# Two scalars in one pass: scaling the squared queries in a graph layer's rows' stage

## The diff under test

The single-column product of the two factors is no longer made, and the pass over the 256 squared queries takes both factors as its two scalars. The semaphore of the steps counts two instead of three per tile. The second hunk changes the value with which a key buffer is filled in `sum_edges`, which is called only in a branch for edges that are not sorted as usual; the trace has no instruction of that line.

```diff
                     dve.wait_ge(nq_root, t + 1)
                     v.tensor_scalar(fq[0:rows(t), b:b + 1], nq[0:rows(t), b:b + 1], 1e-12, None, ALU.max).then_inc(fq_step, 1)
-                    dve.wait_ge(fq_step, 3 * t + 1)
+                    dve.wait_ge(fq_step, 2 * t + 1)
                     v.reciprocal(fq[0:rows(t), b:b + 1], fq[0:rows(t), b:b + 1]).then_inc(fq_step, 1)
-                    dve.wait_ge(fq_step, 3 * t + 2)
-                    v.tensor_tensor(fq[0:rows(t), b:b + 1], fq[0:rows(t), b:b + 1], rqk[0:rows(t), b, 0:1], ALU.mult).then_inc(fq_step, 1)
-                    dve.wait_ge(fq_step, 3 * t + 3)
-                    v.tensor_scalar(qk2[0:rows(t), b, 0:C], qk2[0:rows(t), b, 0:C], fq[0:rows(t), b:b + 1], None,
-                                    ALU.mult).then_inc(q2f_ready, 1)
+                    dve.wait_ge(fq_step, 2 * t + 2)
+                    v.tensor_scalar(qk2[0:rows(t), b, 0:C], qk2[0:rows(t), b, 0:C], fq[0:rows(t), b:b + 1],
+                                    rqk[0:rows(t), b, 0:1], ALU.mult, ALU.mult).then_inc(q2f_ready, 1)
...
-                    nc.vector.memset(key_lo[:, :], 0.0).then_inc(e_wide, 1)
+                    nc.vector.memset(key_lo[:, :], -1.0).then_inc(e_wide, 1)
```

## What the kernel has to compute

```python
xn = _layernorm(x, axis=-1)                       # x is 6250 x 256, float32
x = x + gnn(xn, edge_index, ...) + mix(xn[None], ...)[0]
x = x + ffn(_layernorm(x)[None], ...)[0]
# in mix:
q, k, v = split(x @ W_qkv + b_qkv)                # N x 256 each
q = q - mean(q); k = k - mean(k)
q2 = q * q; k2 = k * k
q2s = sum(q2, axis=channels); k2s = sum(k2, axis=channels)
k2 = l2_normalize(k2 / (k2s + 1e-7), axis=rows)
q2 = l2_normalize(q2 / (q2s + 1e-7), axis=channels)   # x / max(norm, 1e-12)
t2 = q2 @ (k2.T @ v) / sqrt(N)
out = (v + t2) @ W_out + b_out
```

## The kernel as it stood

| what | value |
|---|---|
| time, median of 3 runs | 2010.76 us (2009.63 to 2011.68) |
| the profiled execution's own time | 2019.06 us |
| its span | 2017.1 us |
| TensorE matmuls, whole span | 1894.1 us busy, 94% |
| VectorE / ScalarE / GpSimd, whole span | 1185.0 / 852.7 / 300.0 us busy |
| 150 to 180 us: TensorE, VectorE busy | 26.45, 25.68 of 30 us, TensorE clock 0.89 |
| 240 to 270 us: TensorE, VectorE busy | 30.00, 27.60 of 30 us, TensorE clock 1.00 |

### Profiler output for the unedited kernel

One profiled execution on the slowest core, in us unless ns is written; L12 is line 12 of the kernel. 1 busy time (PEld: TensorE's weight loads), 2 busy tenths in 40 slices (PEclk: granted clock), 3 DMA queues, 4 the chain that ended last, 5 costly groups with the idle time before them and its releaser, 6 DMA issues. The chain is left out here.

```text
span 2017.1 us, 45282 instructions
## 1 busy us (share of the span) xinstructions
PE 1894.1 (94%) x18843; PEld 1415.6 (70%) x18843; DVE 1185.0 (59%) x2748; ACT 852.7 (42%) x1970; POOL 300.0 (15%) x417
## 2 busy tenths in 40 slices
PE   3598989999999999999979999999999999999598
PEld 3254555555555555555559999999999999998476
DVE  6788887666666666666605555555555555555322
ACT  1577765665656665666602222222222222222100
POOL 3133110000000000000021111111111111111033
PEclk7698999999999999999989999999999999999599
DMA  3133322223232222223254444444444444442087
GB/s 97 51 108 94 93 74 104 121 97 129 97 129 97 122 104 109 117 97 129 96 187 142 144 144 144 144 140 144 143 143 143 144 143 143 142 142 78 13 269 241
DMA packets 92702, 252.13 MB, mean 125 GB/s; under 512 B 14143, under 2 KB 59347, under 8 KB 79939
## 3 DMA queue, kind: packets, MB, share of 16 engines
q1 hardware_dynamic: 69225, 218.83, 30.4%
q10 hardware_dynamic: 21096, 25.65, 3.6%
q0 software_dynamic: 2176, 4.75, 0.9%
HBM read 131.99 MB, written 118.02 MB: 124 GB/s over the span
## 5 line engine op out<-in xcount | busy, mean ns | idle before, releaser
L1392 PE MATMUL ps<-hs,at 128*128 128x512 f16 x2401 | 669.8, 379 | 0.3 <-POOL at L1209 0.3
L1611 PE MATMUL ps<-at,big 128*128 128x128 f16 x9604 | 576.8, 219 | 7.0 <-DMA at<-at_scratch 7.0
L1611 PEld LDWEIGHTS ps<-at,big 128*128 128x128 f16 x9604 | 555.7, 98 | 34.6 <-issue 8.4
L1448 ACT CAST at<-ps 128x392 f16<-128x392 f32 x784 | 375.0, 486 | 289.5 <-PE ps L1353 274.1
L1353 PE MATMUL ps<-big 128*128 128x98 f16 x3136 | 471.6, 208 | 8.1 <-DVE big L1293 8.1
L1353 PEld LDWEIGHTS ps<-big 128*128 128x128 f16 x3136 | 297.8, 98 | 142.6 <-DVE big L1293 9.7
L1392 PEld LDWEIGHTS ps<-hs,at 128*128 128x128 f16 x2401 | 230.1, 97 | 149.0 <-issue 1.8
L1293 DVE TENSOR_TENSOR big<-iota_lo,key_lo 128x1024 f16<-128x1024 f16 x392 | 268.2, 684 | 0.0
L1293 DVE TENSOR_TENSOR big<-iota_hi,key_hi 128x784 f16<-128x784 f16 x392 | 218.9, 559 | 1.1 <-PE ps L1353 1.0
L1725 DVE SCALAR_TENSOR_TENSOR big<-ps,small,blogb 128x512 f32<-128x512 f32 x49 | 36.8, 751 | 231.0 <-PE ps L1647 231.0
L1828 POOL TENSOR_TENSOR key_lo<-key_lo,big 128x512 f32<-128x512 f32 (+1 forms) x49 | 61.9, 1264 | 706.4 <-ACT big L1786 706.4
(11 more groups left out here) (281 smaller groups left out, 2298.0 us busy)
## 6 DMA issues: line engine op xcount, KB each, us to landing
at_scratch<-at SPq DMA_DIRECT2D x49, 1568.0 KB, 5.2
at<-at_scratch SPq DMA_DIRECT2D x49, 1568.0 KB, 6.9
xT_scratch<-big SPq DMA_DIRECT2D x98, 128.0 KB, 2.0
big<-xT_scratch SPq DMA_DIRECT2D x49, 256.0 KB, 3.3
wT_scratch<-big ACTq DMA_DIRECT2D x49, 256.0 KB, 2.0
hs<-wT_scratch SPq DMA_DIRECT2D x49, 256.0 KB, 3.4
big<-in_x_dram SPq DMA_DIRECT2D x96, 128.0 KB, 2.4
x_scratch<-big ACTq DMA_DIRECT2D x48, 128.0 KB, 1.7
```

The costliest lines, as they stand in the source:

```text
L1392: mm = te.matmul(ps[:, 2 + b, :], lhsT=at[:, b, k * P:(k + 1) * P], rhs=hs[:, k, :], start=(k == 0), stop=(k == T - 1))
L1448: a.copy(to.rearrange("p k (i j) -> p k i j", j=WIN), ps[:, BANKS[m % len(BANKS)], 0:UW * KC].rearrange("p (i k j) -> p k i j", i=UW, j=WI ...
L1611: mm = te.matmul(ps[:, b, c * NT:(c + 1) * NT], lhsT=hs2[:, k, h * C + c * P:h * C + (c + 1) * P], rhs=at[:, b, k * P:(k + 1) * P], start= ...
```

## On the chip

The kernel needs nearly the same time, 0.36% less.

The changed kernel takes 2004.22 us (median of 7 runs, 2000.85 to 2006.24) against 2011.14 us before (median of 7, 2009.63 to 2016.32). The ratio is 0.9964 with a 95% interval of 0.9951 to 0.9978: it is faster by 7.2 us, by 4.4 to 9.9 us with the interval.

A forecast was written before the change was run, and what follows sets the result against it. VectorE was taken to pace the rows' stage where key parts are made, some 28 of 49 tiles, TensorE the plain tiles. 32 tiles at 0.14 to 0.24 us, less about 1.5 us, gave 4.5 us off: 2006.3 us, range 2002.3 to 2010.3.

The forecast's parts named there:

- 32 tiles would each save 0.14 to 0.24 us: Rows' stage, VectorE's queue: product gone, scaling takes two scalars; 4.5 to 7.7 us saved in all.
- less 1.5 us: Rows' stage: about 1.5 us taken off because TensorE takes the lead over again in parts of some groups.
- the waiting in the product's mean: Rest of the product's 303 ns, waiting beside GpSimd's addition; half of that 0.10 us a tile was counted.
- the sum's lower bound of 0.14 us: Per tile in the rows' stage: what is left of the product's 0.20 us after the two-scalar scaling's cost.
- the waiting beside GpSimd's addition: It may fall on VectorE's scaling instead, which already took 0.74 us beside such an addition.
- the clock of 0.89 in the key tiles: TensorE's granted clock, 1.00 after the key tiles; shifted waits might bring it another drop.
- the three waits of VectorE for TensorE: Key tiles of the rows' stage: the only times VectorE waited for TensorE there, 7.3 us in all.
- The way to the other side: Scaling meets GpSimd's addition more often, TensorE's clock drops again: 0.2 us more in 28 tiles, 2016 us; slower by over 0.2%: 0.06.

The follow-up runs named there:

- the repeats: The kernel before and the changed kernel, each run again with no edit: 2010.57 us (ratio 0.9997) and 2003.7 us (ratio 0.9967).

## Looking back

### Why the time fell by 7 us, and where the forecast fell short

**The main cause.** Where edge keys are made beside the rows, VectorE's queue sets the pace (28 of 30 us busy in the changed kernel). The product of single columns held the queue in every tile, 0.20 us undisturbed. With the product put back and everything else as in the changed kernel, the time was that of before (2011.39 against 2011.27 us, ratio 1.0001). With a second product added it was 7.6 us more by the ratio. So the gain of 7.2 us belongs to the pass that left. It came in two parts, of similar size by the estimates below.

**The part in VectorE's queue, 3 to 4 us.** The forecast said that 32 tiles would each save 0.14 to 0.24 us, less 1.5 us, together 4.5 us. A group of four key tiles takes 17.01 us with the change and mostly 17.39 to 17.58 us without it, where TensorE's clock did not fall: 0.10 to 0.14 us a tile. VectorE's pass that opens the next stage starts at 278.5 us, against 282.3 us with the product kept and 281.3 us with the old queue and six small spare matmuls put into TensorE's longest wait, all without clock falls in the key groups: 2.8 to 3.8 us. The mechanism was right and the size slightly too large. The mis-sized term is the waiting in the product's mean, 0.10 us a tile, half of which was counted as saved: the saving lies at or under the sum's lower bound of 0.14 us.

**Where the product's 300 ns went.** The forecast said that the waiting beside GpSimd's addition might fall on the scaling. It did, and fully: product and scaling together took 752 ns in the mean, and the scaling alone takes 720 ns. The second scalar is not what made it long: with two scalars and the product kept it took 454 ns. The scalings shown beside GpSimd's addition end 0.14 to 0.15 us after it, and so does the one that by the records starts 0.05 us before the addition (181.40 against 181.45 us) and takes 0.93 us. What makes the pass end so late is not shown. With GpSimd's addition cut to one column, the scaling took 418 ns in the changed kernel, and the kernel before became 12.8 us faster, with no clock fall left in the key groups of its trace. So this meeting was dearer than the pass that the change removed.

**The part in TensorE's clock, 3 to 4 us, which the forecast did not have.** It read the clock of 0.89 in the key tiles only as a way for the time to rise, and counted the three waits of VectorE for TensorE, 7.3 us in all, only as the few moments in which TensorE leads. Those three waits were the falls themselves: each ends some 6 us behind the first slow matmuls of a fall of TensorE's clock (124.6, 162.4 and 200.1 us), and in the changed kernel all three are gone. In the two traces of before, and in the one with a second product, TensorE's granted clock fell from 1.00 to 0.50 in three, two and three of the seven key groups, each time after a wait of 1.5 to 1.9 us for VectorE, and seven of the eight falls made a group 2.6 to 3.2 us longer. In neither trace of the changed kernel did it fall in a key group. When six small spare matmuls were put into that wait in the kernel before, the longest wait was 0.6 us, no fall was left in the trace, a group stayed at 17.39 to 17.52 us, and the time fell to 2007.15 us (ratio 0.9979, 0.9964 to 0.9994, which is 4.2 us). The 3 us or so from there to the changed kernel are the queue's part again.

What decides a fall is not shown. The wait's length alone is not it: one fall came after a wait of 1.49 us, while the changed kernel waits 1.49 to 1.51 us in twelve groups of its two traces without one, and with the product kept one trace had waits of 1.8 to 1.9 us and no fall. Seven of the eight groups with a fall also have a second, short wait of TensorE, for the scaling, of 0.17 to 0.64 us, and the twelve groups of the changed kernel have none; but the nine groups without a fall in the two traces of before have it too, of 0.25 to 0.45 us. Whether its absence has to do with the clock was not tested. In the traces shown here a fall in the key groups came only after a wait for the normalized rows, of 1.49 to 1.88 us.

**The way to the other side** did not come. The forecast priced a longer scaling and more clock falls at 2016 us. The longer scaling came, at 720 ns in the mean, but in place of the product's waiting and not on top of it; the falls went away instead.

**The range** of 2002.3 to 2010.3 us held the 2004.22 us, which lies 2.1 us under the forecast 2006.3 us. That distance is the missing clock part, less the excess in the queue's part. So the nearness of the two numbers is in part luck: two errors of opposite sign stand against each other, and the queue's part alone would have given about 2007 to 2008 us.

**What stays open.** Moving the maximum out of VectorE shortened a key group by another 0.27 us, yet the kernel was no faster (2004.11 us). Its trace shows a later rise of the clock at the start of the stage, worth 2.3 us there. The first trace of before has such a late rise too and the second has not, so it is not peculiar to this kernel, but one trace does not say how often each kernel has it.

### What to carry to other kernels

Count a pass of single columns by what its start-to-start step holds in the queue (0.20 us here), not by its mean duration (300 ns here), which may hold waiting that only moves to the next pass, as it did here (the scaling went from 452 to 720 ns). Where a queue makes TensorE wait once in a while, look at the clock behind each wait in more than one trace: filling the wait gained 4.2 us here by the ratio, against 2.8 to 3.8 us for the work in the queue. Where VectorE waits for TensorE in a stage that VectorE paces, look for such a fall just ahead, as the three of before had it (7.3 us in all). Before removing passes beside GpSimd, see which ones grow when they meet it (the scaling took 0.41 us alone and 0.69 to 0.93 us beside the addition): holding GpSimd's addition back until VectorE was at other passes gained 5 us on top of the change (1998.52 us), and together with the maximum moved into ScalarE's root it gave 1996.39 us.

### What the runs showed of the hardware

- A VectorE pass of 256 float32 elements with one scalar took 0.35 us and with two 0.41 us; in the first trace of the changed kernel the 38 passes that started from 0.06 us before to 0.30 us after the start of GpSimd's addition took 0.59 to 0.94 us and ended 0.14 to 0.16 us after it, and three that started 0.63 to 0.70 us after its start took 0.41 us.
- With the maximum moved away, the same meeting stretched a pass over two columns from 0.157 to 0.518 us in the mean, by 0.36 us, where it had stretched the scaling of 256 elements by 0.31 us (0.41 us alone, 0.72 us in the mean).
- In the two traces of the kernel before, TensorE's granted clock fell from 1.00 to 0.50 behind waits of 1.49 and 1.58 us and behind the three of 1.87 and 1.88 us, and not behind nine others of 1.50 to 1.75 us; with the product kept it fell behind none, at up to 1.88 us. One fall made four projection matmuls take 3.78 instead of 1.98 us.
- In the 28 runs of before beside the repeats, the granted clock over the whole span and the mean time go together: 2013.9 us at 0.965, 2011.4 us at 0.966, 2010.0 us at 0.968 and 2007.5 us at 0.969. The changed kernel took 2003.2 us at 0.969 in its repeats, 4.3 us less at the same clock.
- Ahead of the key groups TensorE's clock was 0.50 from 81 to 85 us in one trace of before and 1.00 in the other, and the first key group then started at 118.1 and 115.6 us.
